# Mixed orders kept in four buffers, stored per two degrees and loaded back while the mixing still runs

### Which function is being tuned?

```python
x_ft = _sht(x)                       # einsum('lmj,bcjm->bclm', P_ANA, rfft(x) * const), 64 degrees l
top = jnp.einsum('bixy,ioxy->boxy', x_ft[:, :, :M1, :M2], w1)      # degrees 0..31, orders 0..31
bot = jnp.einsum('bixy,ioxy->boxy', x_ft[:, :, -M1:, :M2], w2)     # degrees 32..63
out_ft = zeros; out_ft[:, :, :M1, :M2] = top; out_ft[:, :, LMAX - M1:, :M2] = bot
g = jnp.einsum('lmj,bclm->bcjm', P_SYN, out_ft) * const            # synthesis, then irfft over m
x = x + irfft(g)
...
y = bn(einsum('tbnc,dc->tbnd', x, lin_w[i]) + lin_b[i], bn_g[i], bn_b[i], bn_m[i], bn_v[i])
```

### Which lines change?

The table of mixed orders in DRAM gets one row for each of the 64 degrees, in the order in which the chunks produce them, and the synthesis table is permuted to match. Buffers that used to be allocated later (`r_raw`, `r_bias`, the projection weights) are allocated first and lent to earlier stages: two of the four weight slots, the first coefficient quarter, the transposed activations and three of the now four `mo` buffers lie in them. Each chunk is stored in two parts, one after each engine's evacuation. After chunk 5 the synthesis table is loaded into the third coefficient slot; after chunk 6 has been evacuated the orders of chunks 0 to 5 are loaded back into the two other weight slots, and chunks 6 and 7 follow one by one. The last coefficient quarter is stored in two halves by two issuing engines, as is the first coefficient load. The transposes and copies of the projection weights move from before the synthesis into its second half.

```diff
 SB = 3
+MO = 4
...
+    syn_bd = syn_bd.reshape(2, 2, L2 // 2, 2, M, P).transpose(0, 2, 1, 3, 4, 5)
...
         kept = sb("r_raw", [P, 10, E * C])
         self.raw, self.last = kept[:, 0:6], kept[0:C - 1, 6:10]
+        self.late_weights = kept[:, 0:8].rearrange("p a f -> p (a f)").rearrange("p (s l m k) -> p s l m k", s=2, l=LQ, k=P)
+        self.spare = kept[:, 8:10]
...
-    mixed = nc.dram_tensor("mixed", [2, L2, P, M // 4 * 16], F32, kind="Internal").ap()
+    mixed = nc.dram_tensor("mixed", [L, P, M // 4 * 16], F32, kind="Internal").ap()
...
-        wc = sb("wc", [P, WS, LQ, M // 4, P], at=both)
+    front = sb("wc_front", [P, 2, LQ, M // 4, P], at=early)
...
+    def wc(n):
+
+        return front[:, n % WS] if n % WS < 2 else routing.late_weights[:, n % WS - 2]
...
-            yT = sb("yT", [P, 2, G * P], at=a)
+        yT = routing.bias[:, :].rearrange("p (k f) -> p k f", k=2)
...
-                if q < 2:
-                    return c1[:, q]
-                done = f_sb[:, (q - 2) * MQ:(q - 1) * MQ].rearrange("p m q r b -> p (m q r b)")
+            done = routing.spare.rearrange("p a f -> p (a f)") if q == 0 else \
+                f_sb[:, (q - 1) * MQ:q * MQ].rearrange("p m q r b -> p (m q r b)")
...
+        def store_last(eng, ip):
+
+            q = M // MQ - 1
+            eng.dma_start(coef.rearrange("(ih ip) l q f -> ip l q ih f", ip=2)[ip, :, q],
+                          quarter(q)[64 * ip:64 * ip + 64].rearrange("p ih m f -> p ih (m f)")).then_inc(s_cw[q % 2], 16)
...
+                sp.wait_ge(s_c1, M // 2)
+                store_last(sp, 0)
+                sp.wait_ge(s_cw[0], 32)
+                sp.wait_ge(s_cw[1], 48)
...
+                act.wait_ge(s_c1, M // 2)
+                store_last(act, 1)
...
+    sblk = sb("sblk", [P, SB, 2, LQ, M, RB], at=early)
+    psyn = sblk[:, 2].rearrange("p h l m f -> p (h l m f)")
+    gin = front[:, :].rearrange("p s l m k -> p (s l m k)").rearrange("p (j o m f) -> p j o m f", j=4, o=16, f=RB)
...
-            mo = sb("mo", [P, 2, 2, LQ * M // 4, RB], at=a)
+        extra = sb("mo_extra", [P, LQ * M // 4 * 2 * RB], at=a)
...
+        def mo(k):
+
+            flat = (routing.spare[:, 0], routing.spare[:, 1], routing.bias[:, :], extra[:, :])[k]
+            return flat.rearrange("p (k h t f) -> p k h t f", k=2, h=2, f=RB)
...
+                def load_gin(n0, n1):
+
+                    for op in range(2):
+                        sp.dma_start(gin[op * L + n0 * 2 * LQ:op * L + n1 * 2 * LQ].rearrange("p j o m f -> p j (o m f)"),
+                                     mixed[n0 * 2 * LQ:n1 * 2 * LQ].rearrange("l (j op o) f -> op l j (o f)", j=4, op=2)[op])\
+                            .then_inc(s_gin, 16)
+
+                load_coef(sp, 0, 0)
+                for n in range(1, SB):
+                    for half in range(2):
+                        load_coef(sp, n, half)
+                for n in range(NCH):
+                    sp.wait_ge(s_mm, n + 1)
+                    if n + SB < NCH:
                         for half in range(2):
+                            load_coef(sp, n + SB, half)
+                    if n + WS < NCH:
+                        load_w(sp, n + WS)
+                    if n == 5:
+                        sp.dma_start(psyn, t["legendre_synthesis"]).then_inc(s_psyn, 16)
+                    for pair in range(2):
+                        sp.wait_ge((s_ed, s_ea)[pair], n + 1)
+                        l0 = (n * 2 + pair) * LQ
+                        sp.dma_start(mixed[l0:l0 + LQ].rearrange("l p f -> p l f"),
+                                     mo(n % MO)[:, pair].rearrange("p h (l m) f -> p (h l) (m f)", l=2)).then_inc(s_mw[n % MO], 16)
+                    if n == 6:
+                        for k, chunks in ((0, 2), (1, 2), (2, 1), (3, 1)):
+                            sp.wait_ge(s_mw[k], STORED * chunks)
+                        load_gin(0, 6)
+                for n in (6, 7):
+                    sp.wait_ge(s_mw[n % MO], STORED * 2)
+                    load_gin(n, n + 1)
...
-                        k = n % 2
+                    k = n % MO
...
-                        need(dve, s_mw[k], n // 2 * STORED)
+                    need(dve, s_mw[k], n // MO * STORED)
...
+                load_coef(act, 0, 1)
...
-    return mixed
+    return psyn.rearrange("p (m q) -> p m q", m=M), gin, s_psyn, s_gin
...
-                sp.dma_start(psyn[:, :, :], t["legendre_synthesis"].rearrange("p (m q) -> p m q", m=M)).then_inc(s_psyn, 16)
                 sp.dma_start(einv[:, :], t["fourier_inverse"]).then_inc(s_einv, 16)
-                for j in range(4):
-                    for op in range(2):
-                        for half in range(2):
-                            src = mixed[half].rearrange("l (j op o) f -> j op l (o f)", j=4, op=2)[j, op]
-                            p0 = op * 64 + half * L2
-                            sp.dma_start(gin[p0:p0 + L2, j].rearrange("p o m f -> p (o m f)"), src).then_inc(s_gin[j], 16)
...
-                dve.wait_ge(s_t, 1)
-                nc.vector.tensor_copy(wqkv[:, :], ps_w[:, 0:3 * C])
-                nc.vector.tensor_copy(bias[0:3, :], ps_b[:, :])
-                split3(nc, chain, [wo[:, n, :] for n in range(3)], ps_w[:, 3 * C:4 * C], rest[:, :])
                 for n2 in range(1, M // 2, 2):
                     dve.wait_ge(s_leg, n2 + 1)
                     evacuate(nc.vector.tensor_copy, n2).then_inc(s_h[1], 1)
+                    if n2 == 9:
+                        dve.wait_ge(s_t, 1)
+                        nc.vector.tensor_copy(wqkv[:, :], ps_w[:, 0:3 * C])
+                    if n2 == 11:
+                        nc.vector.tensor_copy(bias[0:3, :], ps_b[:, :])
+                    if n2 == 13:
+                        split3(nc, chain, [wo[:, n, :] for n in range(3)], ps_w[:, 3 * C:4 * C], rest[:, :])
...
                 pe.wait_ge(s_psyn, 16)
+                pe.wait_ge(s_gin, 16 * 6)
                 for n in range(M):
                     j, at = n // (M // 4), n % (M // 4)
-                    if at == 0:
-                        pe.wait_ge(s_gin[j], 16 * 4)
+                    if n == M // 2:
+                        pe.wait_ge(s_scaled, 1)
+                        for i in range(4):
+                            nc.tensor.transpose(ps_w[:, i * C:(i + 1) * C], lw[:, i, :], ident[:, :])
+                        for i in range(4):
+                            ins = nc.tensor.transpose(ps_b[:, i * C:(i + 1) * C], bpart[:, i, :], ident[:, :])
+                        ins.then_inc(s_t, 1)
```

More of the change, by code:

```diff
@@ L124, in build @@
         s_par = sem("norm_parameters_loaded")
-        mixed = spectral_conv(nc, t, sb, pb, sem, x_sb, ident, minus_half, routing, par_rows, s_par)
         routing.allocate(sb)
         with ExitStack() as a:
-            weights = synthesis_and_weights(nc, t, sb, pb, sem, ident, minus_half, a, mixed, par_rows, s_par, routing)
+            weights = SpikeWeights(sb, a)
+            with ExitStack() as early:
+                loaded = spectral_conv(nc, t, sb, pb, sem, x_sb, ident, minus_half, early, routing, par_rows, s_par)
+                synthesis_and_weights(nc, t, sb, pb, sem, ident, minus_half, weights, loaded, par_rows, s_par, routing)
+            weights = weights.wqkv, weights.wo, weights.bias, weights.ones, weights.einv, weights.s_einv
             opcode_and_spikes(nc, t, sb, pb, sem, x_sb, ident, minus_half, weights, slots, routing)
@@ L159, in scatter, with __init__ @@
         nc.gpsimd.indirect_dma_start(slots, bass.IndirectOffsetOnAxis(at, 0), x_sb[:, tile, :], None).then_inc(self.s_sc, 16)
+class SpikeWeights:
+    def __init__(self, sb, a):
+        self.wqkv = sb("wqkv", [P, 3 * C], at=a)
+        self.wo = sb("wo", [P, 3, C], BF16, at=a)
+        self.bias = sb("bias", [P, 4 * C], BF16, at=a)
+        self.ones = sb("ones", [P, B, P], BF16, at=a)
+        self.einv = sb("einv", [P, 2 * C], at=a)
 class Chain:
@@ L200, in inverse_deviation, with spectral_conv @@
     return nc.gpsimd.tensor_tensor(tmp[:, 3, :], tmp[:, 2, :], minus_half[:, 0:tmp.shape[2]], ALU.pow)
[L203 removed]
+def spectral_conv(nc, t, sb, pb, sem, x_sb, ident, minus_half, early, routing, par_rows, s_par):
     coef = nc.dram_tensor("coefficients", [H, L, M // MQ, MQ * RB], F32, kind="Internal").ap()
[L207 to L512 removed]
@@ new lines, in spectral_conv, with need, load_coef, _ @@
+    sblk = sb("sblk", [P, SB, 2, LQ, M, RB], at=early)
+    psyn = sblk[:, 2].rearrange("p h l m f -> p (h l m f)")
+    gin = front[:, :].rearrange("p s l m k -> p (s l m k)").rearrange("p (j o m f) -> p j o m f", j=4, o=16, f=RB)
+    s_psyn = sem("c_legendre_loaded")
+    s_gin = sem("mixed_loaded")
+    with ExitStack() as a:
+        extra = sb("mo_extra", [P, LQ * M // 4 * 2 * RB], at=a)
+        ps_m = pb("ps_m", [P, 2, M // 2, P], at=a)
+        s_cc = [sem(f"coefficients_loaded_{k}") for k in range(SB)]
+        s_zero = [sem(f"m_blocks_zeroed_{k}") for k in range(SB)]
```

(126 more changed lines are left out.)

306 lines of the change are left out of this document (144 added, 162 removed).

### What does the profiler show before the change?

How to read it: one execution, slowest core, us unless ns; L and a number is a source line. 1 busy time by engine, 2 the same in 40 slices (tenths; PEclk the granted TensorE clock), 3 DMA queues, 4 the chain that set the end, 5 groups by cost and what they waited for, 6 DMA issues and landing times. The chain is left out here.

```text
span 1264.6 us, 23599 instructions
## 1 busy us (share of the span) xinstructions
PE 983.9 (78%) x6627; PEld 827.6 (65%) x6628; DVE 841.6 (67%) x2676; ACT 627.2 (50%) x1334; POOL 562.9 (45%) x730
## 2 busy tenths in 40 slices
PE   9959758766677676586867541299999999999997
PEld 7849736544456555464655430188888888888886
DVE  7724436745878989888675583166666666666665
ACT  3435414457597776867653440144444444444443
POOL 3310001102313666666654777455455545555454
PEclk9979969877779877968787555599999999999999
DMA  8669588700010100000000000111111111111110
GB/s 345 274 183 302 169 224 208 183 20 20 20 51 20 42 27 25 12 28 16 27 14 25 27 20 34 53 37 43 44 42 46 49 49 51 38 49 48 48 40 2
DMA packets 83330, 93.56 MB, mean 74 GB/s; under 512 B 7708, under 2 KB 75548, under 8 KB 79929
## 3 DMA queue, kind: packets, MB, share of 16 engines
q1 hardware_dynamic: 74201, 75.33, 20.1%
q0 software_dynamic: 9056, 17.33, 4.2%
HBM read 56.07 MB, written 38.32 MB: 75 GB/s over the span
## 5 line engine op out<-in xcount | busy, mean ns | idle before, releaser
L1692 POOL DMA_INDIRECT out_dram<-res,index x155 | 154.0, 994 | 216.9 <-DVE res L1758 195.7
L1801 ACT ACTIVATE sil<-ps_h 128x512 f32<-128x512 f32 x155 | 92.5, 597 | 253.0 <-PE ps_h L1853 253.0
L1723 DVE TENSOR_TENSOR act_rows<-ps_h,sil 128x512 f32<-128x512 f32 x155 | 107.3, 692 | 132.1 <-ACT sil L1801 132.1
L1872 PE MATMUL ps_y<-r_raw,aT 128*128 x1240 | 163.8, 275 | 0.0
L159 POOL DMA_INDIRECT slots<-x_sb,r_pos x128 | 131.2, 1025 | 50.9 <-issue 36.0
L1872 PEld LDWEIGHTS ps_y<-r_raw,aT 128*128 128x128 f32 x1240 | 150.7, 192 | 0.1
L1851 PE MATMUL ps_h<-r_raw,uTh 128*128 x310 | 136.8, 441 | 1.6 <-DVE uTl L1717 1.6
L1852 PE MATMUL ps_h<-r_raw,uTh 128*128 x310 | 123.8, 399 | 0.0
L1853 PE MATMUL ps_h<-r_raw,uTl 128*128 x310 | 122.2, 394 | 0.0
L1051 PE MATMUL ps_q<-wqkv,zT 128*128 128x256 f32 x256 | 115.0, 542 | 0.0
L1163 POOL TENSOR_TENSOR x_sb<-x_sb,sy 128x256 f32<-128x256 f32 x64 | 43.9, 687 | 145.4 <-ACT sy L1309 145.2
(11 more groups left out here) (238 smaller groups left out, 2398.9 us busy)
## 6 DMA issues: line engine op xcount, KB each, us to landing
wc<-in_mixing_weights SPq DMA_DIRECT2D x8, 2048.0 KB, 12.8
slots<-zero SPq DMA_DIRECT2D x4, 2652.0 KB, 23.2
pay<-slots SPq DMA_DIRECT2D x39, 272.0 KB, 2.8
x_sb<-in_token_rows SPq DMA_DIRECT2D x8, 1088.0 KB, 5.8
sblk<-coefficients SPq DMA_DIRECT2D x16, 256.0 KB, 6.0
mixed<-mo SPq DMA_DIRECT2D x16, 256.0 KB, 8.0
gin<-mixed SPq DMA_DIRECT2D x16, 256.0 KB, 14.4
r_raw<-in_L_ffn_W SPq DMA_DIRECT2D x8, 508.0 KB
```

Of the source, the lines that this page charges most:

```text
L1692: nc.gpsimd.indirect_dma_start(out_rows, bass.IndirectOffsetOnAxis(at, 0), res[:, m % RES, :], None, bounds_check=TOKENS - 1, oob_is_err=F ...
L1723: nc.vector.tensor_tensor(act_rows[:, k], ps_h[:, k, :, DFF:], sil[:, k], ALU.mult).then_inc(s_act, 1)
L1801: nc.scalar.activation(sil[:, k], ps_h[:, k, :, 0:DFF], ACT.Silu).then_inc(s_sil, 1)
L1872: ins = nc.tensor.matmul(dst, aT[:, k, (2 * e + h) * P:(2 * e + h + 1) * P], raw[:, 4 + h, col], start=(h == 0), stop=(h == 1))
```

### What were the times without the change?

| | before |
|---|---|
| median of 3 runs | 1266.79 us |
| profiled execution: its time | 1266.47 us |
| profiled execution: its span | 1264.6 us |
| TensorE (matmul) busy | 983.9 us, 78% |
| VectorE busy | 841.6 us, 67% |
| ScalarE busy | 627.2 us, 50% |
| GpSimd busy | 562.9 us, 45% |
| mean DMA rate over the span | 74 GB/s |

### Did it help?

Change in run time: +1.4%.

The changed kernel takes 1284.51 us (median of 4 runs, 1282.6 to 1287.21) against 1267.99 us (median of 4, 1259.28 to 1272.92) for the kernel before: a ratio of 1.0139, 95% interval 1.008 to 1.0199. It is slower by 1.4%, where 0.9% faster was forecast.

The account below looks back on a forecast made before the run. Barriers of all engines were taken to pass any saving between about 74 and 195 us on to the end. 1 + 5 + 8 - 3 = 11 us off 1266.8 us gave 1256 us, range 1248 to 1264.

Parts of the forecast that it names:

- Turn from mixing to synthesis: Between last mixing matmul and first synthesis matmul: the 20.7 us gap shrinks to about 12.5 us, a gain of 8.
- Mixing: In mixing, four output buffers return some 5 us of the 5.9 us TensorE loses to VectorE's waits for stores.
- Front: Ahead of mixing: the barrier comes about 1 us sooner with the last coefficient store in halves.
- The part that expected nothing of the parallel first load: Ahead of mixing: the parallel first load gives nothing, since VectorE's three memsets hold the first matmul anyway.
- Synthesis: In synthesis, eight transposes (2.2 us) and VectorE's copies and splits (2 us) now fall there, a loss of about 3 us.
- The rival named in the prediction: Early load and table crowd one queue: mixing gains nothing, last two chunks land late, 3 us moved weight work; 1270 us.

### Why was the prediction wrong?

1256 us were forecast and 1284.5 us measured. The main cause of the measured slowdown is the way in which the mixed orders are loaded back: cut into transfers of unsuitable shapes, and with TensorE waiting for all 4 MB instead of the first quarter. With the load-back put back as it was in the old kernel, and all else of the change kept, the kernel took 1260.0 us, 0.9955 of the kernel before (0.9931 to 0.998), and its first synthesis matmul came 22.9 us sooner. The new load-back thus costs some 23 us (24.5 us between the medians of two sessions).

From the last mixing matmul to the first synthesis matmul it was 14.5 us with the old load-back, 29.6 us with four late transfers of 32 partitions that TensorE awaits together, 48.7 us with the changed kernel's six transfers issued late, and 37.3 us in the changed kernel itself. So the wait for everything costs 15.1 us (some 2 us of it a longer load), the shapes cost 19.1 us, and the early start gives 11.3 us back. An early start with better shapes was not tested.

The terms one by one:

- **Turn from mixing to synthesis: forecast 8 us shorter, measured 16.6 us longer.** This is the step that failed. The prediction counted the 3 MB of the early load as already under way and gave them no time on the path, gave chunk 7's store behind them 4 us, and gave nothing to the last 1 MB behind that store, nor to TensorE's wait for all of it. From the first early load to the first synthesis matmul it took 41.1 us (150.20 to 191.31). The old kernel read the same orders in 16 transfers of 32 partitions at 220 GB/s; the new one reads 3 MB in two transfers of 48 partitions with 32 KB each at about 131 GB/s, and 1 MB in four transfers of 8 partitions at about 67. The store of the last chunk stands behind the 3 MB in one queue and landed 21.9 us after its issue, in median of the two parts; only then may its orders be read.
- **The transfers are slow because of their cut, not because of the early start.** Issued after all stores, the same six transfers needed 42.5 us. Cut into four of 32 partitions, everything else equal, they needed 23.4 us. With the last stores and loads on a second queue the first matmul came at 192.2 us instead of 191.3 us, and the last store still took 21.7 us to land, so a second queue is no remedy.
- **What in the cut does it.** Two things. Joining the 8-partition transfers into 16-partition ones saved 6.3 us: before, the DMA share was 0.48 to 0.53, after it 1.06. The Trainium skill, page "DMA: Bandwidth & Descriptors", section "Why a DMA increments its semaphore by 16 and not by 1", states that a transfer is spread over the largest number of engines up to 16 that divides the slowest dimension of both its sides, so 8 partitions use 8 engines; this case's trace agrees, with a share of 0.53 and 0.48 against 1.06. The larger part, 12.7 us (36.1 - 23.4), is that the long transfers into 48 and 16 partitions of one half run at 123 to 143 GB/s where those into 32 run at 213 to 216. Shorter ones (8 KB per partition, also 48 and 16) ran at 198 to 203 GB/s with the halves alternating and at 169 to 182 one half after the other; whether their length or the 16-partition transfer that follows each one helps was not separated. Two long ones issued by two engines reached 211 GB/s while both halves were written at once, although both read pieces of the same 48 rows of DRAM. So the limit is not an engine's own pace, and the shared rows make the writing side more likely than the reading side. That with 48 partitions the work falls unevenly on shared write paths, and that long transfers keep it there, fits all runs, but was only argued: no run shows which engine writes where. The Trainium skill, page "SBUF — State Buffer", section "Door 1: The DMA port swizzle (why `[64,N]` ≈ `[32,N]`)", states that partitions 0 to 63 reach 8 of 16 ports, the same as 0 to 31, with an asymptote of about 218 GB/s; the trace agrees for 32 partitions with 213 to 226 GB/s. By the number of ports alone 48 partitions would do as well; the measured 131 GB/s say otherwise and decide. By the table of ports in that section of the Trainium skill, partitions 0 to 47 put eight partitions on each of four ports and four on each of four others; with its 27.2 GB/s per port the full ones would allow 163 GB/s, an estimate that explains a part of the loss.
- **Mixing: forecast 5 us shorter, measured 2.1 us** (87.59 to 154.13 us before, 89.56 to 153.97 us after). The direction was right and the size wrong. The four buffers removed VectorE's 18.9 us of waits for stores, but the coefficients became the next limit: VectorE waited for them four times, 16.1 us in all, and each of TensorE's three stalls left (1.37, 1.12 and 0.90 us) comes behind an evacuation that stood behind such a wait. TensorE's stalls fell by 2.5 us; a lower clock at the start of the mixing (0.63 against 0.96 from 92 to 97 us) made its busy time 0.4 us longer.
- **Front: forecast 1 us sooner, measured 2.0 us later.** The last coefficient quarter, issued at 74.2 us before and at 74.1 us after, landed so that the barrier fell at 80.0 us before and at 82.0 us after. Of the two half stores, the one on ScalarE's queue needed 7.4 us to land, while a whole one had needed 5.4. The part that expected nothing of the parallel first load held: VectorE's memsets still stood in front.
- **Synthesis: forecast 3 us longer, measured 0.6 us** (first synthesis matmul to first matmul of the next block: 20.5 us before, 21.1 us after). The eight transposes take 1.2 us here instead of 2.2 us, since TensorE's granted clock is 1.0 (2.4 GHz) there and was 0.50 (1.2 GHz) in the old gap, where TensorE had stood idle ahead of them; and VectorE's copies fit into its idle stretches of about 1.2 us between evacuations.

The measured differences add up: 2.0 - 2.1 + 16.6 + 0.6 = 17.1 us, against 17.0 us of the spans. The rival named in the prediction (a crowded queue in which mixing gains nothing and the last chunks land late) had the last chunks right, but not the size (1270 us), and mixing did gain 2.1 us. The crowd was not what counted: with every store out of the way the same transfers were as slow. What the rest of the change is worth is seen with the load-back undone: first synthesis matmul at 168.4 us instead of 174.9 us, mostly because the 2 MB table has moved out of the gap.

### What carries over to other kernels?

Before a load is moved to an earlier, "free" place, price the new shape as carefully as the place: partitions per transfer, bytes per partition, and which half of SBUF neighbouring transfers write. Price also what the first consumer must now wait for: a first quarter or everything, 15.1 us here. The trace gives the shape in two numbers. A DMA share of 1.0 with a low rate (131 GB/s here, where 220 had been reached) went with engines that were held up by something outside themselves: a second queue for the last store and loads did not help, and only writing the other half at the same time raised the rate. A share of one half went with half of the engines having no part. And a wait that sits on an engine with slack (18.9 us of VectorE, 5.9 us of TensorE) is worth at most what the critical engine loses to it, less what the next limit takes.

### What did the runs show of the hardware that was not expected?

- Loading 4 MB of the same rows into the same SBUF bytes, from the first issue to the first use: four transfers of 32 partitions 23.4 us; sixteen of 48 and 16 partitions 24.2 us alternating halves, 26.8 us one half after the other; four of 48 and 16 partitions 36.1 us; six of 48, 8 and 8 partitions 42.5 us.
- Long transfers into one half's 48 partitions move 123 to 143 GB/s with every engine busy; beside their twin in the other half, 211 GB/s in the 5 us in which both queues moved the same amount.
- Two loads of 1.5 MB issued at the same moment (152.05 us) on two queues did not start together: the second queue moved nothing before 158 us. A store of 0.5 MB on that second queue, beside such loads, took 21.7 us to land.
- Splitting a store of 1 MB into two halves on two queues did not shorten it: 5.0 and 7.4 us to landing, against 5.4 us in one piece.
